# Attention on one core: values of two pairs in one run, the softmax shift split after its transpose

## What was changed

- TensorE: the values of two pairs are multiplied in one run, at every odd pair, for pairs `pair - 3` and `pair - 2`; denominators come straight behind them, and the pair's fourth product after both. The last two pairs' values of the last unit stand behind the loop.
- Shift: the maxima `mtop` (8 columns) are transposed as they are, at the end of pair 14. ScalarE multiplies the 8 rows by -1 into `mhigh`, after tile 29; VectorE forms the remainder `mlow` from the same bank, after the first read of pair 15. The scaling and the remainder on 128 x 8 and the copy of 16 rows go. The transpose has a semaphore of its own, so the maxima's semaphores count products alone; `mx` gets two buffers. The product that takes the transpose's bank waits for `mlow`.
- `add` moves ahead of the fourth read of its pair.
- `copy_v` goes from VectorE to ScalarE, behind tile 12 of a head's second unit; `read_out` goes from after tile 1 to after tile 4.
- ScalarE's loop runs by turns of eight units.

```diff
+    MAX_CREDIT = 16 * MAXES
-        mx = sb("b_mx", [P, QT, CHUNKS])
+        mx = sb("b_mx", [P, 2, QT, CHUNKS])
-        mneg = sb("b_mneg", [P, 2 * QT])
-        mrow = sb("b_mrow", [2 * QT, P], F32R)
+        mhigh = sb("b_mhigh", [QT, P], F32R)
+        mlow = sb("b_mlow", [QT, P], F32R)
...
+        def bank_free(eng, u, m):
+            here = place_of(u, m)
+            there = here - back(max_bank, here, SLOTS)
+            if is_unit(u, 0):
+                if m >= 3:
+                    eng.wait_ge(max_read, maxima(m - 2))
+            elif there == T_AT:
+                eng.wait_ge(shift_low, done(u))
+            elif there < 0:
+                eng.wait_ge(max_read, maxima(u * MAXES + there + 1))
+            else:
+                eng.wait_ge(max_read, maxima(u * MAXES + (there if there < T_AT else there - 1) + 1))
...
             def transpose_shift(u):
-                pe.wait_ge(packed, done(u + 1))
+                pe.wait_ge(top_ready, done(u + 1))
                 if not is_unit(u, ALL - 1):
-                    pe.wait_ge(max_read, done(transposed_slot(u) - back(max_bank, T_AT, SLOTS) + 1))
-                pe.transpose(pmax[max_bank(T_AT)][0:2 * QT, 0:P], mneg[:], ident[:]).then_inc(max_mm, 1)
+                    pe.wait_ge(max_read, maxima((u + 1) * MAXES + T_AT - 3 + 1))
+                pe.transpose(pmax[max_bank(T_AT)][0:QT, 0:P], mtop[:], ident[:]).then_inc(turned, 1)
...
-                        if pair:
-                            times_v(u, head, par, c, pair - 1)
-                        elif behind:
-                            times_v(u - 1, head, par if c else 1 - par, (c - 1) % UNITS, PAIRS - 1)
-                        for m in products[3:]:
-                            max_product(u + ahead, m, t_par, t_buf)
-                        if pair == PAIRS - EARLY and not (final and place == TURN - 1):
-                            transpose_shift(u + 1)
+                        if pair % 2:
+                            for old in (pair - 3, pair - 2):
+                                if old >= 0:
+                                    times_v(u, head, par, c, old)
+                                elif behind:
+                                    times_v(u - 1, head, par if c else 1 - par, (c - 1) % UNITS, PAIRS + old)
                         if pair % (OCT // 2) == OCT // 2 - 1:
                             ...
+                        for m in products[3:]:
+                            max_product(u + ahead, m, t_par, t_buf)
+                        if pair == PAIRS - EARLY and not (final and place == TURN - 1):
+                            transpose_shift(u + 1)
...
+            def high_shift(u):
+                act.wait_ge(turned, done(u + 1))
+                act.wait_ge(shift_in, done(u * 32))
+                act.activation(mhigh[:], pmax[max_bank(T_AT)][0:QT, 0:P], ACT.Copy,
+                               scale=-1.0).then_inc(shift_high, 1)
+
+            def copy_v(head, par):
+                act.activation(vst[:, par, :, :], v_tok[:, :, bass.ds(head * HD, HD)],
+                               ACT.Copy).then_inc(v_in, 1)
...
-                    if behind and kt == 1:
+                    if behind and kt == 4:
                         read_out(u - 1)
                     if behind and kt == OCT + 2:
                         read_den(u - 1)
+                    if values and kt == OCT + 4:
+                        act.wait_ge(times_v_done, done(head * UNITS * PAIRS))
+                        copy_v(head + 1, 1 - par)
+                    if shift and kt == 2 * (PAIRS - EARLY) + 1:
+                        high_shift(u + 1)
...
+            def top(u, b):
+                dve.wait_ge(max_read, maxima((u + 1) * MAXES))
+                dve.wait_ge(turned, done(u))
+                dve.tensor_reduce(mtop[:], mx[:, b], AX.X, ALU.max).then_inc(top_ready, 1)
+
+            def low_shift(u):
+                dve.wait_ge(shift_high, done(u + 1))
                 dve.wait_ge(shift_in, done(u * 32))
-                dve.tensor_copy(mrow[:], pmax[max_bank(T_AT)][0:2 * QT, 0:P]).then_inc(max_read, 1)
+                dve.scalar_tensor_tensor(mlow[:], pmax[max_bank(T_AT)][0:QT, 0:P], -1.0, mhigh[:].bitcast(F32),
+                                         ALU.mult, ALU.subtract).then_inc(shift_low, 1)
...
+                        if pair == PAIRS - EARLY and shift:
+                            top(u + 1, (place + 1) % 2)
+                        for n in range(PER_PAIR):
+                            if n == PER_PAIR - 1 and pair % (OCT // 2) == OCT // 2 - 1:
+                                o = pair // (OCT // 2)
+                                add(u * OCTS + o, o % 2)
+                            if products:
+                                read_max(u + ahead, products[n], (place + ahead) % 2)
+                            if n == 0 and pair == PAIRS - EARLY + 1 and shift:
+                                low_shift(u + 1)
```

More of the change, by code:

```diff
@@ L360, in stage_attention @@
         max_read = sem("b_max_read")
-        mlink = sem("b_mlink")
-        packed = sem("b_packed")
+        top_ready = sem("b_top_ready")
+        turned = sem("b_turned")
+        shift_high = sem("b_shift_high")
+        shift_low = sem("b_shift_low")
         out_read = sem("b_out_read")
@@ L387, in place_of, with maxima @@
             return m if m < T_AT and not is_unit(u, 0) else m + 1
[L389 to L393, removed]
+        def bank_free(eng, u, m):
[10 more added lines that the diff above has]
+                eng.wait_ge(max_read, maxima(u * MAXES + (there if there < T_AT else there - 1) + 1))
+        def maxima(n):
+            return n + MAX_CREDIT
         def is_unit(u, n):
@@ L411, in _ @@
             for s in counted:
-                sp.sem_inc(s, CREDIT + 1 if s in (max_mm, max_read) else CREDIT)
+                sp.sem_inc(s, MAX_CREDIT if s in (max_mm, max_read) else CREDIT)
             sp.dma_start(ident[:], ident_d).then_inc(consts, 16)
@@ L425, in load_shift @@
             def load_shift(u, b):
-                sp.wait_ge(max_read, done(transposed_slot(u) + 1))
-                for half in range(2):
+                sp.wait_ge(shift_low, done(u + 1))
+                for half, row in ((0, mhigh), (1, mlow)):
                     sp.dma_start(qst[SUMS + half:SUMS + half + 1, b, :].bitcast(F32).rearrange(
                         "o (t j) -> o t j", j=P),
-                        mrow[half * QT:(half + 1) * QT, :].bitcast(F32)).then_inc(shift_in, 16)
+                        row[:].bitcast(F32)).then_inc(shift_in, 16)
             def store(u, head, c):
@@ L515, in max_product @@
                 t, j = m // CHUNKS, m % CHUNKS
-                pe.wait_ge(max_read, done(slot_of(u, m) - back(max_bank, place_of(u, m), SLOTS) + 1))
+                bank_free(pe, u, m)
                 pe.matmul(pmax[max_bank(place_of(u, m))][:], qst[0:SUMS, b, t * P:(t + 1) * P],
@@ L611, in _ @@
             turn(TURNS - 1, False, True)
-            times_v(ALL - 1, HEADS - 1, 1, UNITS - 1, PAIRS - 1)
+            for pair in (PAIRS - 2, PAIRS - 1):
+                times_v(ALL - 1, HEADS - 1, 1, UNITS - 1, pair)
             denominators(ALL - 1, OCTS - 1)
@@ L626, in read_den, with unit @@
                 act.activation(outd[:], pden[:], ACT.Copy).then_inc(den_read, 1)
-            def unit(u, behind):
+            def high_shift(u):
[6 more added lines that the diff above has]
+                               ACT.Copy).then_inc(v_in, 1)
+            def unit(u, head, par, c, behind, values, shift):
                 for kt in range(KT):
@@ L645, in unit, with turn @@
                         read_den(u - 1)
-            unit(0, False)
-            with act.Fori(1, ALL) as u:
-                unit(u, True)
+                    if values and kt == OCT + 4:
[3 more added lines that the diff above has]
+                        high_shift(u + 1)
+            def turn(i, first, final):
+                for u, head, par, c in units(i):
+                    place = par * UNITS + c
+                    unit(u, head, par, c, not (first and place == 0),
+                         c == 1 and not (final and par == HEADS_PER_TURN - 1), not (final and place == TURN - 1))
+            copy_v(0, 0)
+            high_shift(0)
+            turn(0, True, False)
+            with act.Fori(1, TURNS - 1) as i:
+                turn(i, False, False)
+            turn(TURNS - 1, False, True)
             read_out(ALL - 1)
@@ L712, in turn @@
                             products = ()
[L713 to L725, removed]
+                        shift = not (final and place == TURN - 1)
+                        if pair == PAIRS - EARLY and shift:
[8 more added lines that the diff above has]
+                                low_shift(u + 1)
             with dve.Fori(0, TURNS - 1) as i:
```

32 lines of the change are left out of this document (8 added, 24 removed).

## The program it belongs to

```python
qn = group_norm(x, gn_w, gn_b)
vn = group_norm(qn, gn_w, gn_b)
q = conv1x1(qn, wq, bq); k = conv1x1(vn, wk, bk); v = conv1x1(vn, wv, bv)
attn = softmax(einsum('bhnd,bhmd->bhnm', q, k) * scale, axis=-1)
out = einsum('bhnm,bhmd->bhnd', attn, v)
out = (conv1x1(out, wo, bo) + x) / sqrt(2)
# then a second layer: linear attention with a 5x5 depthwise branch, projection, batch norm, residual
```

## The kernel as it stood

| | |
|---|---|
| median of 3 runs | 5409.26 us |
| profiled execution, time | 5410.59 us |
| its span, first to last instruction | 5408.7 us |
| granted TensorE clock, mean | 0.983 |
| busy: TensorE / weight loads | 5157.6 us (95%) / 2506.7 us (46%) |
| busy: VectorE / ScalarE / GpSimd | 4045.6 (75%) / 2747.3 (51%) / 3102.1 (57%) |
| maxima's reads, L662, x4096 | 2567.2 us, 682 ns each |
| Exp, L639, x4096 | 2155.0 us, 602 ns each |
| GpSimd's additions, L498 and L492 | 2441.8 + 611.4 us, 2385 and 2388 ns each |
| values' products, L545, 8192 records | 1093.5 us |

### One profiled run, no edit

The page is one execution under the profiler, slowest core; times in us unless marked ns, Lnnn a source line. Parts: engine busy times, 40 slices in busy tenths (PEclk is TensorE's granted clock), DMA queues, the critical chain, the costliest instruction groups (busy, mean ns, idle before and its releaser), DMA issues. The chain is left out here.

```text
span 5408.7 us, 98815 instructions
## 1 busy us (share of the span) xinstructions
PE 5157.6 (95%) x31976; PEld 2506.7 (46%) x31976; DVE 4045.6 (75%) x5266; ACT 2747.3 (51%) x5088; POOL 3102.1 (57%) x1336
## 2 busy tenths in 40 slices
PE   6989999999999999999999999999978999999887
PEld 3434444444444444444444444444426555555433
DVE  3228888888888888888888888888845877687633
ACT  1114666666666666666666656666651334434402
POOL 0005888888888888888888888888870000000000
PEclk9998999999999999999999999999989999999998
DMA  3230010000000000000000000001112010000254
GB/s 150 93 124 10 11 27 23 14 25 13 26 23 16 23 13 26 23 15 23 15 24 25 14 23 21 17 25 45 40 64 84 5 35 24 31 17 29 70 164 159
DMA packets 97199, 217.28 MB, mean 40 GB/s; under 512 B 12848, under 2 KB 22192, under 8 KB 93616
## 3 DMA queue, kind: packets, MB, share of 16 engines
q1 hardware_dynamic: 96816, 211.85, 12.4%
HBM read 131.07 MB, written 80.22 MB: 39 GB/s over the span
## 5 line engine op out<-in xcount | busy, mean ns | idle before, releaser
L662 DVE TENSOR_REDUCE b_mx<-b_pmax 128x1 f32<-128x512 f32 x4096 | 2567.2, 682 | 530.1 <-PE b_pmax L518 525.7
L639 ACT ACTIVATE b_prob<-b_pscore 128x512 f32<-128x512 f32 x4096 | 2155.0, 602 | 1323.3 <-PE b_pscore L532 1314.6
L498 POOL TENSOR_TENSOR b_sums<-b_sums,b_prob 128x1024 f32<-128x1024 f32 x1024 | 2441.8, 2385 | 524.5 <-DVE b_sums L687 358.7
L518 PE MATMUL b_pmax<-b_kst,b_qst 96*128 96x512 f32 x4096 | 1772.8, 436 | 50.7 <-DVE b_mx L662 29.0
L532 PE MATMUL b_pscore<-b_qst,b_kst 98*128 98x512 f32 x4096 | 1658.3, 406 | 15.9 <-issue 9.7
L518 PEld LDWEIGHTS b_pmax<-b_kst,b_qst 96*128 96x128 f32 x4096 | 779.7, 190 | 1122.2 <-DVE b_mx L662 983.6
L545 PE MATMUL b_pout<-b_prob,b_vst 128*32 128x512 f32 x8192 | 1093.5, 606 | 0.0
L532 PEld LDWEIGHTS b_pscore<-b_qst,b_kst 98*128 98x128 f32 x4096 | 777.7, 190 | 391.6 <-issue 226.0
L492 POOL TENSOR_TENSOR b_sums<-b_prob 128x1024 f32<-128x1024 f32 x256 | 611.4, 2388 | 452.5 <-ACT b_prob L639 447.3
L1308 DVE SCALAR_TENSOR_TENSOR d_dsum<-d_ypad,d_dw,d_dsum 128x2048 f32<-128x2048 f32 x288 | 682.1, 2368 | 10.2
L1091 POOL TENSOR_TENSOR d_num_w<-d_vks,d_mask 128x128 f32<-128x128 f32 x8 | 3.6, 454 | 762.9 <-ACT d_vks L1269 762.9
(11 more groups left out here) (130 smaller groups left out, 2380.6 us busy)
## 6 DMA issues: line engine op xcount, KB each, us to landing
b_kst<-scratch_kh SPq DMA_DIRECT2D x32, 512.0 KB, 9.2
b_qst<-scratch_qh SPq DMA_DIRECT2D x128, 128.0 KB, 2.5
scratch_att<-b_outn SPq DMA_DIRECT2D x128, 128.0 KB
scratch_num<-d_num SPq DMA_DIRECT2D x64, 256.0 KB, 2.0
f_num<-scratch_num SPq DMA_DIRECT2D x8, 2048.0 KB, 10.1
f_rden<-scratch_rden SPq DMA_DIRECT2D x64, 256.0 KB, 9.5
a_x<-in_x SPq DMA_DIRECT2D x4, 2048.0 KB, 14.6
scratch_qh<-a_high SPq DMA_DIRECT2D x8, 1024.0 KB, 4.0
```

The costliest lines, as they stand in the source:

```text
L498: pool.tensor_tensor(acc, acc, p[:, step, :], ALU.add).then_inc(pool_added, 1)
L518: pe.matmul(pmax[max_bank(place_of(u, m))][:], qst[0:SUMS, b, t * P:(t + 1) * P], kst[0:SUMS, par, j * BANK:(j + 1) * BANK], start=True, s ...
L639: act.activation(prob[:, kt % PBUF, half * BANK:(half + 1) * BANK], pscore[score_bank(hs)][:], ACT.Exp, scale=SCALE).then_inc(exped, 1)
L662: dve.tensor_reduce(mx[:, t, j:j + 1], pmax[max_bank(place_of(u, m))][:], AX.X, ALU.max).then_inc(max_read, 1)
```

## Measured

Faster: a run takes 1.5% less time than it did.

| | before | after |
|---|---|---|
| median | 5409.05 us (4 runs, 5408.44 to 5410.91) | 5331.22 us (4 runs, 5328.23 to 5336.47) |
| ratio of the two, 95% interval | | 0.9853 (0.9841 to 0.9866) |
| span of the profiled execution | 5408.7 | 5330.8 |
| busy: TensorE / VectorE / ScalarE / GpSimd | 95 / 75 / 51 / 57% | 96 / 75 / 52 / 58% |
| distance of transposes, mean of 63 | 55.89 us | 54.58 us |

The time fell by 78 us where 75 was forecast. A double pair is counted from one row of values to the next: the first ends at the second row of values (2012.30), the second, with denominators, at the third (2019.58). Then comes the stretch with the shift. The answering rows of before are the earlier trace rows.

A forecast was written before the change was run, and what follows sets the result against it. TensorE's order was taken to set the time, with GpSimd becoming the bound by a hair after the change. 54.5 a unit plus 0.19 loop and 0.03 copy gives 54.7 against 55.89, times 63 = 75 us: 5334, range 5280 to 5395.

The forecast's parts named there:

- Runs of values given back to the banks: TensorE's double pairs: 6.22 and 7.07 us, three banks taking back nearly all saved changes; an oct falls 13.41 to 13.29.
- One bound: Slow bound for runs of values: 0.05 us more an oct than before, if the values-to-values step is 1.00.
- The shift: Stretch with the transpose at pairs 14 and 15: costs 1.23 us a unit over 7.07, where it cost 1.85.
- nothing saved: Slow bound of the shift's term: the shift still costs its 1.85 us a unit.
- rival (c): Low part waits 1.6 to 2.4 us for GpSimd's addition; 5460 at 2.0; chance 0.13 together with late-landing shift rows.
- Values' copy: Copy on ScalarE behind pair 6's first tile: 1.1 us estimated, ending its double pair 0.4 later.
- The move itself is worth nothing and protects the next stretch: VectorE's add ahead of the fourth read, beside the long run of values: no gain of its own, protects the following stretch.
- GpSimd as the bound by a hair: GpSimd's additions need 13.63 us an oct, 54.52 a unit, against TensorE's new 54.39.
- Rival (b): VectorE's add waits for GpSimd in most octs, fourth read late, TensorE's next stretch late: 5370 us; chance 0.19.
- a sign of (b): VectorE adds over 2 us, with late fourth reads, would show the add waiting for GpSimd.
- The low part: VectorE's remainder from the PSUM bank takes 0.27 us, without the lock that excludes GpSimd operations.
- The sum: Whole unit: 54.5 us plus 0.19 for the loop and 0.03 of the copy, 54.7 against 55.89; 75 us over 63 units.

The follow-up runs named there:

- 6: Changed kernel with VectorE's maxima taken over 256 of the 512 columns of each bank: 5298.04 us, 38 below the changed kernel.
- 7: Changed kernel with maxima over 256 columns and the second of GpSimd's additions in place cut to 128 columns: 5102.76 us, 233 below the changed kernel.
- 2: Changed kernel with values of one pair at a time in the old order, outputs read after tile 1: 5355.46 us, 0.9884 of before.
- 1: Kernel before with values in runs, later read of outputs and add ahead of the fourth read, old shift and copy: 5606.85 us, 3.45% slower than before.
- 8: Changed kernel with an extra, unused VectorE reduction of 128 x 2048 behind the maximum over the chunks: 5565.20 us, 229 above the changed kernel.
- 9: Changed kernel with an extra, unused VectorE reduction of 128 x 1024 behind the maximum over the chunks: 5521.34 us, 185 above the changed kernel.
- 5: Changed kernel with the values' copy back on VectorE, behind its fourth read of pair 1: 5388.41 us, 53 above the changed kernel.
- 3: Changed kernel with VectorE's add behind the fourth read of its pair, as before the change: 5616.72 us, 281 above the changed kernel.
- 4: Changed kernel with the second of GpSimd's additions in place cut from 1024 to 128 columns: 5326.63 us, 9 below the changed kernel.
- experiment 12: Changed kernel timed again, unaltered, on another chip: 5335.83 us, 0.9852 of the kernel before.

## Afterwards

### Why the prediction was right, point by point

- **Runs of values given back to the banks.** Right in size: 6.20 and 7.04 to 7.28 against 6.22 and 7.07. Shown by 6 and 7: without the banks' hold and GpSimd's the kernel with the runs is 233 us faster. One bound was summed wrong: with a values-to-values step of 1.00 an oct would be 6.34 + 7.19 = 13.53, 0.12 more than before and not 0.05; the step was 0.86 to 0.87, so nothing hung on it.
- **The shift.** 1.23 a unit over a plain stretch was forecast; 8.26 against 7.04 is 1.22. That it was the larger part is shown by 2 (some 47 us with the moved add, the copy 13, of some 80). What was missed is what it guards against: the bound "nothing saved" for this term was far too mild. With runs of values the old shift costs not 1.85 but over 5 a unit (1), since the clock fell behind nearly every standing of some 2 us there. The prediction had no term for the clock. Judged by 8 and 9, rival (c), a delay of the same kind, would have been dearer than its 5460; it didn't occur and wasn't run.
- **Values' copy.** 1.06 us on ScalarE (1.1 estimated), 0.40 to its stretch (0.4 forecast). Left on VectorE it costs 53 us (5).
- **The add.** "The move itself is worth nothing and protects the next stretch" holds in its second half: without it the change is 199 us slower than before (3). As a necessary edit it should have had its price in the text.
- **GpSimd as the bound by a hair.** Waits of 1.16 at a distance of 13.6, and 9 us from 4; the alternating distances of 13.64 and 13.54 make 54.4 a unit, and plain units are 54.1 to 54.6. Rival (b), where the add waits and the fourth read comes late, happens in part. Of the 241 adds from 500 to 3800, 209 took over 1.5 us where a free one takes 1.22, and 79 took over the 2 us that the prediction named as a sign of (b). Its premise is thus true, its price is not: the add of 2.59 made the read 0.25 late, so by that measure only one of more than about 2.34 does harm, and 19 of the 241 are longer.
- **The low part.** The Trainium skill (SBUF — State Buffer, Who interferes with whom) states that a VectorE instruction with at most one SBUF input, outside the two-port modes, doesn't contend with GpSimd. The trace agrees for the low part, with one source in PSUM: 267 to 269 ns in all 15 instances from 2000 to 2800, while in experiment 1 the remainder with two sources in SBUF took 1631 in the mean. The prediction left the exception out, and a single SBUF source alone is no protection here: the scaling before, with one, took 1343 in the mean, and the copy of experiment 5 up to 2.88 us. Whether these two ran in such a mode no trace shows.
- **The sum.** 54.7 a unit, 54.58 measured; 63 x 1.32 = 83 at the transposes, of which 5 are given back behind them. Only 0.4 of these lie in the last unit, which stays as long as forecast. Another 3.7 lie between the last denominators and the first output product (30.92 before, 34.60 after), where the denominators' transfers took longer; in the trace of experiment 12 this stretch is 31.77, so it isn't the change's doing. The forecast's 75 was short by 8 at the transposes and long by those 5: that it came within 3 us is partly luck.

### What to carry to other kernels

Where one engine alternates two kinds of work, longer runs save changes but lengthen the stretch that the other engines must follow through a fixed number of banks. Work the stretch out start by start, with the consumer's distance and the time from its start to the producer's release, for every consumer; a consumer that looks idle on the whole can still take back all of the gain. Before lengthening a stretch, move out of it whatever the consumer does on the side, here the shift, the copy and the add.

### What the runs showed of the hardware that I had not expected

- A short standing of TensorE can cost several times its length. In experiment 9 a standing of 0.79 us, close behind a shorter hold, was followed by 7.5 us at 0.54 of full speed, mostly 1.2 GHz. In experiment 3 TensorE stood 0.88 in nearly every oct and the granted clock from 500 to 3800 stayed at 0.99. In experiment 5 it fell behind eight standings of over 2 us and not behind two others of 2.15 and 2.18. So the length of a standing doesn't decide it alone; what does stays open, I didn't test it.
- A VectorE instruction on 128 x 8 elements took 2.22 us, its neighbour of the same size 0.17, by whether it met a GpSimd addition; a copy took 0.68 or 2.5 for the same reason. The low part, with its sources in PSUM and one SBUF tile, shows nothing of that: 267 to 279 ns in all 64 instances.
